# Band attention with queries, keys and values laid out in DRAM in the order in which the builds read them

**Trace summary.** The page is one execution under the profiler, slowest core; times in us unless marked ns, Lnnn a source line. Parts: engine busy times, 40 slices in busy tenths (PEclk is TensorE's granted clock), DMA queues, the critical chain, the costliest instruction groups (busy, mean ns, idle before and its releaser), DMA issues. The chain is left out here.

```text
span 4176.3 us, 47591 instructions
## 1 busy us (share of the span) xinstructions
PE 3479.3 (83%) x17329; PEld 1741.4 (42%) x17329; DVE 2425.5 (58%) x4104; ACT 1680.8 (40%) x2670; POOL 1143.2 (27%) x975
## 2 busy tenths in 40 slices
PE   6889999986579989999899799938883778778799
PEld 2334433332233333333333265614551455456465
DVE  2999999999457767677677133265613233344212
ACT  4655555554214545555555412111122334334222
POOL 2667677667321001220000000001222223211000
PEclk9999999999879999999999899969996889889799
DMA  2222222222231111211120100021222854653100
GB/s 78 71 67 70 68 69 68 67 69 72 51 59 35 22 30 32 41 36 29 28 37 7 46 16 10 5 97 56 70 71 86 150 95 91 120 82 51 32 15 20
DMA packets 210060, 232.04 MB, mean 56 GB/s; under 512 B 58695, under 2 KB 160408, under 8 KB 208524
## 3 DMA queue, kind: packets, MB, share of 16 engines
q1 hardware_dynamic: 206764, 220.72, 23.0%
q0 software_dynamic: 3072, 8.39, 0.6%
HBM read 183.13 MB, written 45.89 MB: 55 GB/s over the span
## 5 line engine op out<-in xcount | busy, mean ns | idle before, releaser
L1365 DVE TENSOR_REDUCE g_mxp<-PS 128x1 f32<-128x512 f32 (+3 forms) x1280 | 722.6, 606 | 222.2 <-PE PS L1511 122.0
L1237 ACT ACTIVATE g_pT<-PS 128x1024 f32<-128x1024 f32 (+3 forms) x640 | 552.4, 894 | 474.6 <-PE PS L1526 279.1
L379 POOL TENSOR_TENSOR WB<-m_dtx,WB 128x1024 f32<-128x1024 f32 x256 | 601.0, 2351 | 294.3 <-DVE WB L523 260.1
L411 ACT ACTIVATE PS<-m_dt,m_A 128x512 f32<-128x512 f32 x512 | 353.1, 691 | 431.0 <-DVE WB L514 430.4
L1503 PE MATMUL PS<-g_KT,WB 96*128 96x512 bf16 (+3 forms) x1280 | 429.3, 363 | 105.9 <-DVE g_mxp L1365 92.9
L608 PE MATMUL PS<-WB,ident 128*128 128x512 f32 x1024 | 503.0, 615 | 0.0
L514 DVE TENSOR_TENSOR_SCAN WB<-PS,m_state,WB 128x512 f32<-128x512 f32 x384 | 469.9, 1263 | 14.9 <-ACT PS L411 14.8
L1526 PE MATMUL PS<-WB,g_KT 99*128 99x512 bf16 (+3 forms) x1280 | 358.1, 352 | 1.2 <-ACT g_pT L1237 0.6
L1503 PEld LDWEIGHTS PS<-g_KT,WB 96*128 96x128 bf16 x1280 | 116.9, 98 | 480.6 <-DVE g_mxp L1365 400.9
L523 DVE TENSOR_TENSOR WB<-WB,PS 128x1024 f32<-128x1024 f32 x256 | 306.2, 1196 | 7.2 <-DVE WB L514 2.6
L1545 PE MATMUL PS<-g_pT,WA 128*32 128x512 f32 (+3 forms) x2560 | 300.9, 542 | 0.6 <-ACT g_pT L1237 0.6
(11 more groups left out here) (309 smaller groups left out, 5360.2 us busy)
## 6 DMA issues: line engine op xcount, KB each, us to landing
WB<-b_rows SPq DMA_DIRECT2D x256, 256.0 KB, 3.2
WB<-in_L_ffn_w SPq DMA_DIRECT2D x18, 1024.0 KB, 7.6
WB<-g_dq SPq DMA_DIRECT2D x96, 128.0 KB, 3.9
WB<-w_dq SPq DMA_DIRECT2D x96, 128.0 KB, 7.7
w_KT<-w_dk SPq DMA_DIRECT2D x96, 128.0 KB, 8.4
g_rden<-g_dn SPq DMA_DIRECT2D x128, 64.0 KB, 2.0
w_dv<-WA SPq DMA_DIRECT2D x8, 1024.0 KB, 4.7
w_V<-w_dv SPq DMA_DIRECT2D x16, 512.0 KB, 12.1
```

The costliest lines, as they stand in the source:

```text
L379: pool.tensor_tensor(hh[:, g % RING, :, :], dtx[:, MB * h:MB * h + MB, :], Bs[:, g % BRING, :].unsqueeze(1) .broadcast_to([P, MB, CH]), AL ...
L411: act.activation(PS[:, 2 + b, :], dt[:, c % 2, m, :], ACT.Exp, scale=Aneg[:, n, m:m + 1]).then_inc(dA_ready, 1)
L1237: act.activation(pT[:, n % 2, 2 * pair:2 * pair + 2, 0:width], PS[:, 2 * pair:2 * pair + 2, at:at + width], ACT.Exp, scale=DH ** -0.5).the ...
L1365: dve.tensor_reduce(mxp[:, q % 6, i % QB, hh:hh + per, k0 // CH if causal else 0], PS[:, 4 + m % 2, :].rearrange("p (h n) -> p h n", h=per ...
```

**Old kernel.**

- median of three runs: 4175.17 us (4169.05 to 4177.55)
- the profiled execution: 4178.09 us, its span 4176.3 us
- granted TensorE clock over the span: 0.927
- PE busy: 3479.3 us (83%)
- VectorE, ScalarE, GpSimd busy: 2425.5, 1680.8, 1143.2 us
- the band attention stage: about 3169 to 3894 us of the span

**Computes.**

```python
def _L1_attn_ref(x, alpha, Wq, bq, Wk, bk, Wv, bv, W_o, Wfc, bfc):
    B, S, D = x.shape                      # 2, 2048, 256
    H, hd, _ = W_o.shape                   # 16, 16
    ...                                    # half: half the width of the band, from x's last rows and alpha
    q = (x @ Wq + bq).reshape(B, S, H, hd).transpose(0, 2, 1, 3)
    k = (x @ Wk + bk).reshape(B, S, H, hd).transpose(0, 2, 1, 3)
    v = (x @ Wv + bv).reshape(B, S, H, hd).transpose(0, 2, 1, 3)
    scores = jnp.einsum('bhqd,bhkd->bhqk', q, k) * inv_sqrt
    band = jnp.abs(idx[:, None] - idx[None, :]) <= half
    scores = jnp.where(band[None, None], scores, -1e+30)
    out = jnp.einsum('bhqk,bhkd->bhqd', jax.nn.softmax(scores, axis=-1), v)
    out = jnp.einsum('bhqd,hdk->bhqk', out, W_o)
    return out.transpose(0, 2, 1, 3).reshape(B, S, D) @ Wfc + bfc
```

**Change tried.**

- **Order of the columns.** The columns of the query and key weights and biases are rearranged within each half, from (head, d) to (d, head). GpSimd does it at the start, from loaded copies `q_raw` and `k_raw`; the biases are loaded as four rows, rearranged by GpSimd, turned by PE and copied by VectorE to the columns that they were loaded into before.
- **DRAM layout.** `dq` and `dk` are kept per batch, half and chunk as [part, d, head, position], so that the eight heads of one part and one d lie together, 8 KB. `dv` is kept per half, 4 KB a partition. The parts of the keys are kept in reverse order (`place`).
- **Row order in QT and KT.** The same six pairs stand in another order (`RUNS`): rows 0 to 47 hold query parts 0, 1, 2 against key parts 2, 1, 0; rows 48 to 79 query parts 0, 1 against key parts 1, 0; rows 80 to 95 part 0 against part 0.
- **Builds.** Three transfers each for QT and KT, to 48, 32 and 16 rows (384, 256 and 128 KB), and one for V: 7 in place of 13.
- **V's store.** Two transfers a chunk, one for each half, in place of one.
- The causal attention keeps its code.

```diff
+RUNS = ((0, 3, 0), (48, 2, 1), (80, 1, 2))
...
-        dq = dram("_dq", (B, 3, D, L), BF16)
-        dk = dram("_dk", (B, 3, 2 * nk * DH, L), BF16)
-        dv = dram("_dv", (B, NJ, P, QB, 2 * nk, 32), F32)
+        if causal:
...
+        else:
+            dq, dk = (dram(n, (B, 2, NJ, 3, DH, NHP, CH), BF16) for n in ("_dq", "_dk"))
+            dv = dram("_dv", (B, NJ, 2, P, QB, nk, 32), F32)
...
+        def place(it, j):
+            return 2 - j if not causal and plan.source[it][0][0] == "k" else j
...
-                        load(qk_bias[:, i, :], a[pre + name].rearrange("(s p) -> p s", p=P),
-                             allow_slow_non_contiguous=True)
+                        load(bias_rows[2 * i:2 * i + 2, :], a[pre + name]
+                             .rearrange("(s p) -> s p", p=P))
...
+                            dst = dst[b, half, c].rearrange("a d h t -> (d h) a t")
+                        sp.dma_start(dst, parts[0:n, it % slots, :, :])\
...
+                            for half in range(2):
+                                sp.dma_start(dv[b, c, half],
+                                             Vst[:, :, nk * half:nk * half + nk, :])\
+                                    .then_inc(v_stored, 16)
...
+                            for row, n, kp in RUNS:
+                                rows = slice(row, row + DH * n)
+                                sp.dma_start(QT[rows, u % QRING, :, :],
+                                             dq[b, half, c, 0:n].rearrange("a d h t -> (a d) h t"))\
+                                    .then_inc(built[u % QRING], 16)
+                                sp.dma_start(KT[rows, region(s, c), :, :],
+                                             dk[b, half, c, kp:3].rearrange("a d h t -> (a d) h t"))\
+                                    .then_inc(built[u % QRING], 16)
+                            sp.dma_start(V[:, region(s, c), :, :, :], dv[b, c, half])\
                                 .then_inc(built[u % QRING], 16)
...
+                    pool.tensor_copy(bias_turned[:, :].rearrange("p (d h) -> p d h", h=NHP),
+                                     bias_rows[:, :].rearrange("p (h d) -> p d h", d=DH))\
+                        .then_inc(swapped, 1)
+                    for to, of in ((q_w, q_raw), (k_w, k_raw)):
+                        for half in range(2):
+                            cells = slice(P * half, P * half + P)
+                            for kd in range(KD):
+                                pool.tensor_copy(
+                                    to[:, kd, cells].rearrange("p (d h) -> p d h", h=NHP),
+                                    of[:, kd, cells].rearrange("p (h d) -> p d h", d=DH))\
+                                    .then_inc(swapped, 1)
...
+                    dve.wait_ge(bias_mm, 1)
+                    chain(dve.tensor_copy(qk_bias[:, :, :].rearrange("p i s -> p (i s)"),
+                                          PS[:, 3, 0:4]))
                     band_edge(dve, chain)
...
                     mm.then_inc(edge_mm, 1)
+                    pe.wait_ge(swapped, 1)
+                    pe.transpose(PS[:, 3, 0:4], bias_turned[:, :], k.ident[0:4, 0:4])\
+                        .then_inc(bias_mm, 1)
...
                     pe.wait_ge(fused, 10)
+                    pe.wait_ge(swapped, 1 + 4 * KD)
```

More of the change, by code:

```diff
@@ L898, in stage_attention @@
             at += 4 * P
+            q_raw, k_raw = (k.WA[:, n:n + KD * D].rearrange("p (c n) -> p c n", c=KD)
+                          for n in (WA_COLS - 2 * KD * D, WA_COLS - KD * D))
+            assert at + QB * 2 * nk * 32 <= WA_COLS - 2 * KD * D
             Vst = k.WA[:, at:at + QB * 2 * nk * 32].rearrange(
@@ L950, in stage_attention @@
             for n in ("rows_st", "rows_in", "den_st", "den_in", "inv_st", "inv_in"))
-        N_BUILD = 2 * len(PAIRS) + 1
+        N_BUILD = 2 * (len(PAIRS) if causal else len(RUNS)) + 1
+        V_STORES = 1 if causal else 2
         n_in = [0]
@@ L1048, in _ @@
                         dst, n = (dk, min(P, 2 * nk * DH)) if kind[0] == "k" else (dq, P)
-                        sp.dma_start(dst[b, :, n * half:n * half + n, CH * c:CH * c + CH]
-                                     .rearrange("a p t -> p a t"), parts[0:n, it % slots, :, :])\
+                        if causal:
+                            dst = dst[b, :, n * half:n * half + n, CH * c:CH * c + CH]\
+                                .rearrange("a p t -> p a t")
+                        else:
+                            dst = dst[b, half, c].rearrange("a d h t -> (d h) a t")
+                        sp.dma_start(dst, parts[0:n, it % slots, :, :])\
                             .then_inc(stored[it % slots], 16)
@@ L1177, in _ @@
                         now = raw[0:n, it % slots, :]
-                        pool.tensor_tensor(now, now, parts[0:n, it % slots, 0, :], ALU.subtract)\
+                        pool.tensor_tensor(now, now, parts[0:n, it % slots, place(it, 0), :], ALU.subtract)\
                             .then_inc(rest1, 1)
@@ L1183, in _ @@
                         pool.wait_ge(cast1, it + 1)
-                        pool.tensor_tensor(parts[0:n, it % slots, 2, :], raw[0:n, it % slots, :],
-                                           parts[0:n, it % slots, 1, :], ALU.subtract)\
+                        pool.tensor_tensor(parts[0:n, it % slots, place(it, 2), :], raw[0:n, it % slots, :],
+                                           parts[0:n, it % slots, place(it, 1), :], ALU.subtract)\
                             .then_inc(cast2, 1)
@@ L1257, in _ @@
                             act.wait_ge(stored[it % slots], 16 * (it // slots))
-                        act.activation(parts[0:n, it % slots, 0, :], raw[0:n, it % slots, :],
+                        act.activation(parts[0:n, it % slots, place(it, 0), :], raw[0:n, it % slots, :],
                                        ACT.Copy)\
@@ L1264, in _ @@
                         act.wait_ge(rest1, it + 1)
-                        act.activation(parts[0:n, it % slots, 1, :], raw[0:n, it % slots, :],
+                        act.activation(parts[0:n, it % slots, place(it, 1), :], raw[0:n, it % slots, :],
                                        ACT.Copy)\
```

52 lines of the change are left out of this document (31 added, 21 removed).

**Estimate beforehand.** In the band attention stage, PE's waits behind builds' transfers were taken as the bound. 4178.1 - 69.1 (shorter waits) - 18 (clock) + 1.3 (start) = 4092, less 2.9 for a median: 4089 us, range 4040 to 4160.

**Effect.** New time over old: 0.9833, so faster.

The changed kernel takes 4107.44 us (median of four runs, 4102.47 to 4113.18) against 4176.36 us before (four runs, 4169.05 to 4188.65): a ratio of 0.9833, 95% interval 0.9813 to 0.9854, some 69 us. Its profiled execution took 4113.18 us, with a span of 4111.4 us and a granted clock of 0.935. In its rows L1583, L1622 and L1560 are L1526, L1565 and L1503 of before.

What follows compares the result with a forecast made beforehand.

Steps and rivals of the forecast that it cites:

- A build is 13.1 us.: Band attention: QT and KT transfers 9.3 us, V 1.5, first issue and last receipt 2.25; 4.7 us shorter than 17.75.
- So it is not the piece: Build transfers: the slow rate, about 125 GB/s, goes with 16 partitions a transfer, not with pieces of 1 or 8 KB.
- The middle for 48 rows: Each 48-row build transfer takes 2.33 us, between bands filled one after another (3 times 1.17) and all at once (1.17).
- Rival C: Builds: all bands of a transfer fill at once, a build of 10.8 us, 4054 us in all; chance 0.17.
- Rivals B: Builds: a transfer's bands fill one after the other, a build stays near 17 us, 4176 us in all; chance 0.12.
- D: Builds: new transfers use fewer than 16 DMA engines, a build of 31.7 us, 4370 us in all; chance 0.05.
- Six issues fewer: Issuing queue: 2.8 us less issuing a build, hidden behind the busy DMA engines; counted as nothing.
- V's store: Two stores in 1 KB pieces for one in 8 KB: 1.4 us better to 0.9 worse, eight times; taken as nothing.
- the stores of the parts: Same pieces and partitions, only their places in DRAM move: nothing, between a gain and a loss of 1.17 us each.
- The start: 1.3 us.: Stage start: turning and copying the biases delays the edge's copy, 1.3 us added (0.6 to 2.5); GpSimd's weight copies hidden.
- The clock: seven stretches, 18 us.: Band attention: of 17 stretches at granted clock 0.50, 2.5 us lost in each, seven go: 18 us.
- What is late next: the same waits.: After the change PE still stops at the same waits behind transfers, 1 to 7 us each; then PE itself bounds.

Runs made afterwards that it cites:

- two experiments from opposite sides: Changed kernel with query and key transfers cut to 16 rows apiece: 4165.36 us; changed kernel with DRAM rows padded so that every piece is 1 KB: 4125.87 us.
- the other order of bands: Changed kernel with the 48-row transfer writing rows 32 to 79 and the 32-row one rows 0 to 31: 4077.09 us.
- 0.15 of a window: Builds due that much later, behind the small transfer of maxima: kernel before 4141.35 us, changed kernel 4089.82, changed kernel with 48-row transfers to rows 32 to 79 4056.69.

**Why the prediction was right, and where it was off.**

The mechanism held, with the sizes of its terms off. PE waits for what is queued behind a build, a shorter build shortens those waits, and the clock gives more on top: 55.7 us of waits, 15.9 of clock (half of 86.35 less 54.58), less 1.1 and, in this execution, 4.1 of clock at the start, make 66.4 of the 67.0 us that the stage lost. The forecast had 85.8 for the same (69.1 + 18 - 1.3). Step by step:

- **"A build is 13.1 us."** This is the term that was mis-sized: 14.06. A build became 3.9 us shorter, not 4.7, and 69.1 scaled by 3.86 / 4.7 is 57 us, near the 55.7 measured. 16 rows took 1.1 us as priced (1.17), 32 rows 1.1 and 1.5, the 48-row pair 2.6 for its second and, with 2.25 of fixed time taken off the 4.7, 2.45 for its first (2.33). V's last landing came 2.2 us behind the one before it, not 1.5. On the mean of the fourteen builds the 48-row pair is in after 7.6 us, where the sum had 6.9 with the fixed time, and V takes 1.9: these two are what the forecast lacked.
- **"So it is not the piece."** Wrong in part. The width is most of it, 2.9 to 3.1 us a build, but the pieces are worth 0.8 to 1.0, by two experiments from opposite sides. The argument from L1040 showed only that 8 KB pieces to 16 rows are still slow, not that 1 KB pieces cost nothing. Two errors met here: the width gave 3 us instead of 4.7, and the pieces gave one that was not counted.
- **The middle for 48 rows** was well chosen for these rows, though it was a middle between two ends that are both real: which end applies depends on which bands of 16 rows are filled together. The 124 GB/s of the 16-row transfers lie 14% above the 109 that the prediction says they agree with, so the order of the bands bears the shared ports out, and that figure does not. Rival C is refuted for the change as made (4054 and 11 us a build), and nearly what the other order of bands gives (4077 and 12). Rivals B (17 us) and D (30 us, idle engines) are refuted by 14.06 us and by engines that stay busy.
- **Six issues fewer, V's store, the stores of the parts: nothing.** The first two were tried and can't be told from nothing; the third was not tried alone.
- **The start: 1.3 us.** 1.1. The three terms named, 0.6, 0.3 and 0.16, put the copy at 3187.5 and not at 3187.8, which is 0.9 us of delay; the 1.3 is not their sum. GpSimd's copies took 0.38 us each, not 0.29, and stayed hidden. The profiled execution lost another 4.1 us to the clock there, which the prediction does not have; the runs do not show that the delay is its cause.
- **The clock: seven stretches, 18 us.** Five stretches, 15.9 us.
- **What is late next: the same waits.** So it is: 67.6 us of them are left in the three rows, with 37.1 for the maxima where about 32 was forecast and 23.8 for the block where about 17 was.

The runs on the order of issue explain the remainder: a small transfer lands with the build that was issued ahead of it. Length and order both count. The order alone gave 35 us in the kernel before, 18 in the changed one and 20 with the other order of the bands; the layout gave 69, and the bands' order 30 more. With 0.15 of a window the waits for the maxima all but vanish at the three lengths of build tried, and the next small transfer becomes the one that waits. What was not tried is to move all small transfers ahead of a build, or to another queue than SP's.

**What to carry to other kernels.**

When PE waits for a small transfer, look first at what was issued ahead of it, on the same queue or, as the builds on ScalarE's queue show, on another: shortening that and moving the small transfer ahead of it are worth measuring apart, since the second can cost one number. A transfer into few partitions is priced by which partitions it fills at a time, so choose the rows of a tile as carefully as the layout in DRAM. After each such repair, look for the next small transfer behind the large one, and for the in-order engine that waits on it.

**What the runs showed of the hardware.**

- The order of bands of 16 rows alone changed a build of 2 MB from 14.06 to 11.96 us; while the 48-row pair was under way the slices show 246 to 410 GB/s into rows 32 to 79, and mostly 98 to 197 into rows 0 to 47.
- Pieces of 1 KB against 4 to 8 KB: 0.8 us on a build of 2 MB, and 1.0 us where the transfers reach 16 rows.
- Behind a build of 2 MB, 8 KB issued 2.4 us after its first transfer and on another queue took 12.6 us to land, 1.2 us less than the build still had.
- Nine executions with the same first 15.3 us of the stage saw the granted clock rise, to stay up for 30 us or more, at 21 to 22 us in five cases and at 31 to 32 us in four.
